# Attention steps grouped in rounds of two, with three rotating PSUM pairs and one 1024-column exponential per step

## The edit

Steps are taken two at a time. A round issues scores x2 (each followed by its side work), two max passes, then `weighted_v` x2 of the same round, where before `weighted_v` lagged by a step. Scores and max passes share three PSUM pairs in rotation; after step 44 scores use two of them and all weight preparation the third. One exponential of 1024 columns replaces two of 512. VectorE's chores are moved between steps, and on VectorE a max reduction now stands after the addition of its step.

```diff
+ROUND = 2
+ROUNDS = UNITS * STEPS // ROUND
+LATE = 22 * ROUND
+LATE_TURNS = [1, 3, 5, 7]
+LOW_RANK_STEPS = [LATE, LATE + 4]
+WFC_STEPS = [2, 3, 4, 5]
+WP_STEPS = [9, 10, 11, 12]
...
+def passes_of(r):
+    first = PASSES + LEAD + ROUND * r
+    return [(n // PASSES, n % PASSES) for n in range(first, first + ROUND) if n < UNITS * PASSES]
+def score_pair(n):
+    return (n // ROUND + n % ROUND) % 3 if n < LATE else n % 2
+def max_pair(n):
+    k = n - PASSES - LEAD
+    if k < 0:
+        return 1 + n % 2
+    return (k // ROUND + 2) % 3 if k % ROUND == 0 else k // ROUND % 3
...
-        WFC_BANKS = [sc[:, 1, :], sc[:, 2, :], sc[:, 3, :], sc[:, 1, :]]
-        WP_BANKS = [sc[:, 2, :], sc[:, 3, :], sc[:, 1, :], sc[:, 2, :]]
+        WFC_BANKS = [spare[g % 2] for g in range(4)]
+        WP_BANKS = [spare[g % 2] for g in range(4)]
...
# row_max
+                k = n - PASSES - LEAD
+                if k >= 0 and k % ROUND == 1:
+                    pe.wait_ge(probs_ready, k // ROUND * ROUND + 1)
+                elif k >= 0:
+                    pe.wait_ge(maxed, n)
...
# scores
+                if n < LATE:
+                    if n % ROUND == 0 and n > 0:
+                        pe.wait_ge(probs_ready, n)
+                    elif n % ROUND == 1:
+                        pe.wait_ge(maxed, PASSES + LEAD + n // ROUND * ROUND - 1)
+                elif n == LATE:
+                    pe.wait_ge(maxed, UNITS * PASSES)
+                else:
+                    pe.wait_ge(probs_ready, n - 1)
...
# wfc_transposes, wp_transposes
-                if g == 3:
-                    pe.wait_ge(w_split, 1)
+                if g >= 2:
+                    pe.wait_ge(w_split, g - 1)
...
-                if g < 3:
-                    pe.wait_ge(w_split, g + 2)
+                if g < 2:
+                    pe.wait_ge(w_split, g + 3)
                 else:
-                    pe.wait_ge(wp_copied, 1)
+                    pe.wait_ge(wp_copied, g - 1)
...
+            for r in range(ROUNDS):
+                u, first = ROUND * r // STEPS, ROUND * r % STEPS
+                passes = passes_of(r)
+                for t in range(first, first + ROUND):
                     scores(u, t)
+                    beside_scores(u, t)
+                for v, j in passes:
+                    row_max(v, j)
...
+                for t in range(first, first + ROUND):
+                    weighted_v(u, t)
...
# exponentials on ScalarE
+                nc.scalar.activation(probs[:, t % RING, :], pairs[:, score_pair(n), :, :].rearrange("p b n -> p (b n)"),
+                                     ACT.Exp, scale=float(D) ** -0.5).then_inc(probs_ready, 1)
...
# chores on VectorE, by (unit, step)
-                      (3, 0): lambda: wfc_combine(range(0, 4)), (3, 1): lambda: wfc_combine(range(4, 8)),
-                      (3, 2): lambda: wp_thresholds(1), (3, 3): lambda: wp_below(1), (3, 5): lambda: wfc_split(0),
-                      (3, 6): lambda: wfc_split(1), (3, 7): lambda: wfc_split(2), (3, 8): lambda: wp_above(1),
-                      (3, 9): lambda: first_sums(0), (3, 10): lambda: wfc_split(3),
+                      (2, 13): lambda: wfc_combine(range(0, 4)), (3, 1): lambda: wfc_combine(range(4, 8)),
+                      (3, 2): lambda: wp_thresholds(1), (3, 3): lambda: wfc_split(0),
+                      (3, 4): lambda: wfc_split(1), (3, 5): lambda: wfc_split(2), (3, 6): lambda: wfc_split(3),
+                      (3, 7): lambda: wp_below(1), (3, 8): lambda: wp_above(1), (3, 9): lambda: first_sums(0),
```

More of the change, by code:

```diff
@@ L53 @@
 WARM_UP = 16
-LOW_RANK_STEPS = [3 * STEPS - 3, 3 * STEPS - 2, 3 * STEPS - 1, 3 * STEPS]
-WFC_STEPS = [4, 5, 6, 9]
-WP_STEPS = [10, 11, 12, 13]
+ROUND = 2
[5 more added lines that the diff above has]
+WP_STEPS = [9, 10, 11, 12]
 SQUARES_ON_POOL = [(f, jj) for f in range(HALVES) for jj in range(JJ)][:-1]
@@ L129, in last_in_bank @@
     return max(i for i in range(len(BANKED)) if i % FRONT_RING == b) + 1
-def ahead(u, t):
-    passes = [(u + 1 + (LEAD + t) // PASSES, (LEAD + t) % PASSES)]
-    return [(v, j) for v, j in passes if v < UNITS]
+def passes_of(r):
[8 more added lines that the diff above has]
+    return (k // ROUND + 2) % 3 if k % ROUND == 0 else k // ROUND % 3
 def layer_kernel(nc, x, xT, wq, wkv, wo, fast_bT, w_fc, w_proj, uT, v_lr, gate, tables, ident_in, out):
@@ L254, in layer_kernel @@
         y2 = y1
-        sc = ps("sc", [P, 4, CHUNK])
-        trio = ps("trio", [P, 3, CHUNK])
+        pairs = ps("pairs", [P, 3, 2, CHUNK])
+        side_bank = ps("side", [P, CHUNK])
         ob = ps("ob", [P, CHUNK])
[L259 to L266, removed]
-        WFC_BANKS = [sc[:, 1, :], sc[:, 2, :], sc[:, 3, :], sc[:, 1, :]]
-        WP_BANKS = [sc[:, 2, :], sc[:, 3, :], sc[:, 1, :], sc[:, 2, :]]
-        SCALE_BANK = sc[:, 3, :]
+        side = side_bank[:, :]
+        FRONT_BANKS = [pairs[:, 0, 0, :], pairs[:, 0, 1, :], side, ob[:, :]]
+        spare = [pairs[:, 2, i, :] for i in range(2)]
+        OUT_BANKS = [[side[:, i * HID:(i + 1) * HID] for i in range(QT)], [spare[1][:, 0:HID], ob[:, 0:HID]]]
+        X1T_BANKS = [spare[1], side]
+        UP_BANKS = [pairs[:, 1, 0, :], pairs[:, 1, 1, :], spare[0], pairs[:, 0, 0, :]]
+        DOWN_BANKS = [[pairs[:, 0, 1, i * HID:(i + 1) * HID] for i in range(QT)], OUT_BANKS[1]]
+        RANK_BANKS = [spare[j // 2 % 2][:, j % 2 * HID:(j % 2 + 1) * HID] for j in range(JT)]
+        WFC_BANKS = [spare[g % 2] for g in range(4)]
+        WP_BANKS = [spare[g % 2] for g in range(4)]
+        SCALE_BANK = spare[0]
         kv_loaded, gates_loaded = sem("kv_loaded"), sem("gates_loaded")
@@ L299, in layer_kernel @@
         factor_done, gated_done, part_done = [sem(n) for n in ("factor_done", "gated_done", "part_done")]
-        fbv_ready, bv_done, rank_ready, wfc_done, wfc_turned, w_rounded, w_split = [
-            sem(n) for n in ("fbv_ready", "bv_done", "rank_ready", "wfc_done", "wfc_turned", "w_rounded", "w_split")]
+        fbv_ready, bv_done, rank_ready, wfc_combined, wfc_turned, w_rounded, w_split = [
+            sem(n) for n in ("fbv_ready", "bv_done", "rank_ready", "wfc_combined", "wfc_turned", "w_rounded", "w_split")]
         wp_done, wp_turned, wp_copied, scale_ready, scale_copied = [
@@ L322, in add_exponentials @@
             if t == 1:
-                eng.wait_ge(probs_ready, 2 * n + hd + 1)
+                eng.wait_ge(probs_ready, n + 1)
                 if u >= 2:
@@ L494, in row_max @@
                 n = u * PASSES + j
-                if n >= 2:
+                k = n - PASSES - LEAD
[3 more added lines that the diff above has]
+                    pe.wait_ge(maxed, n)
+                elif n >= 2:
                     pe.wait_ge(maxed, n - 1)
@@ L505, in row_max @@
                 keys = slice(j // TILES * CHUNK, (j // TILES + 1) * CHUNK)
-                banks, kv = MAX_PAIRS[j % 2], u % KVH
+                banks, kv = pairs[:, max_pair(n), :, :], u % KVH
                 nc.tensor.matmul(banks[:, 0, :], qa[0:D, u, 0, queries], ka[0:D, kv, keys], start=True, stop=True)
@@ L517, in scores @@
                     pe.wait_ge(q_split, UNITS)
+                if n < LATE:
[5 more added lines that the diff above has]
+                    pe.wait_ge(maxed, UNITS * PASSES)
+                elif n == LATE + 1:
+                    pe.wait_ge(probs_ready, n - 1)
+                else:
+                    pe.wait_ge(probs_ready, n - 1)
                 for hd in range(2):
@@ L520, in scores @@
                         pe.wait_ge(front_copied, max(last_in_bank(hd), count_to(("qb", 0, hd))))
[L522 to L526, removed]
+                    bank = pairs[:, score_pair(n), hd, :]
+                    nc.tensor.matmul(bank, ka[:, kv, keys], qa[:, u, hd, :], start=True, stop=False)
+                    mm = nc.tensor.matmul(bank, kb[:, kv, keys], qb[:, u % 2, hd, :], start=False, stop=True)
+                mm.then_inc(scores_ready, 1)
             def weighted_v(u, t):
                 n, kv = u * STEPS + t, u % KVH
-                pe.wait_ge(probs_ready, 2 * (n + 1))
+                pe.wait_ge(probs_ready, n + 1)
                 if t == 0 and u == 0:
@@ L575, in low_rank @@
                 pe.wait_ge(maxed, UNITS * PASSES)
+                if js[0] > 0:
+                    pe.wait_ge(wfc_combined, 1)
                 for j in js:
                     u_tile = u_stacks[j // NAT_TILES][:, j % NAT_TILES * P:(j % NAT_TILES + 1) * P]
-                    mm = nc.tensor.matmul(sc[:, j // 2, (j % 2) * HID:(j % 2 + 1) * HID], u_tile, v_stack,
-                                          start=True, stop=True)
+                    mm = nc.tensor.matmul(RANK_BANKS[j], u_tile, v_stack, start=True, stop=True)
                 mm.then_inc(rank_ready, 1)
@@ L583, in wfc_transposes @@
                 h, q = g // 2, g % 2
-                pe.wait_ge(wfc_done, 1)
-                if g == 3:
-                    pe.wait_ge(w_split, 1)
+                pe.wait_ge(wfc_combined, 2)
```

(116 more changed lines are left out.)

## What the kernel has to compute

```python
qg = x @ Wq;  q, gate = qg[..., :512], qg[..., 512:]
k, v = x @ Wk, x @ Wv                      # 8 query heads, 2 KV heads, D = 64
q, k = rope(q), rope(k)                    # first 16 of 64 dimensions
attn = softmax(q @ k.T / sqrt(64))         # 2048 keys per batch
out = ((attn @ v) * silu(gate)) @ Wo
x = layernorm(x + out)
h = bitlinear(x, w_fc) + g * (x @ v_lr.T @ fast_b.T @ u.T)
r = relu(h)
return layernorm(x + bitlinear(r * r, w_proj))
# bitlinear: weights rounded to -1, 0, 1, times the mean |w| of each row
```

## Where the time went without the edit

| what | us |
|---|---|
| time, median of 3 (lowest to highest) | 269.24 (268.13 to 269.29) |
| span of the profiled execution, slowest core | 266.2 |
| PE busy / DVE busy / ACT busy / POOL busy | 246.8 / 211.1 / 132.4 / 124.3 |
| start of the scores of one step to the next, with a max pass, at 122.84 | 2.58 |
| the same without a max pass or side work, at 190.30 | 2.15 |
| ACT ACTIVATE `probs` 128x512, mean of 128 | 0.596 |
| DVE TENSOR_REDUCE `maxp`, mean of 64 | 1.218 |
| DVE TENSOR_TENSOR `acc` 128x512, mean of 56 | 0.976 |

### Profiler output for the unedited kernel

How to read it: one execution, slowest core, us unless ns; L and a number is a source line. 1 busy time by engine, 2 the same in 40 slices (tenths; PEclk the granted TensorE clock), 3 DMA queues, 4 the chain that set the end, 5 groups by cost and what they waited for, 6 DMA issues and landing times.

```text
span 266.2 us, 3567 instructions; the slowest of 8 cores (261.1 to 266.2 us)
## 1 busy us (share of the span) xinstructions
PE 246.8 (93%) x1234; PEld 142.2 (53%) x1234; DVE 211.1 (79%) x300; ACT 132.4 (50%) x248; POOL 124.3 (47%) x112
## 2 busy tenths in 40 slices
PE   5898989999999799999999999999999988999890
PEld 5676777865444343444353434355446535388890
DVE  1157969486789996699999979988799595589675
ACT  0367877654536335343544533454554367563160
POOL 5036466523444513446943444955345484536130
PEclk9799999999999979999999999999999997999998
DMA  5991000150000020000000200000100000000001
GB/s 99 238 249 57 0 4 0 31 161 1 0 1 2 0 79 0 0 2 1 0 0 0 82 0 0 0 0 10 71 1 2 0 0 0 1 2 0 0 22 59
DMA packets 6209, 7.85 MB, mean 29 GB/s; under 512 B 704, under 2 KB 4688, under 8 KB 6192
## 3 DMA queue, kind: packets, MB, share of 16 engines
q1 hardware_dynamic: 5392, 7.03, 9.6%
q10 hardware_dynamic: 800, 0.59, 1.0%
HBM read 7.10 MB, written 0.52 MB: 29 GB/s over the span
## 4 chain that ended last, share of the span: by engine, by line
PE 76%; DVE 10%; DMA 4%; issue 4%; POOL 2%; ACT 2%; SPq 0%; ACTq 0%; POOLq 0%; DVEq 0%
PE ob L537 24%; PE trio L524 16%; PE trio L525 11%; PE sc L507 8%; DMA xT_sb<-in_xT 4%; PE trio L406 4%; PE ob L406 2%; DVE maxp L1243 2%; PE trio L547 2%; DVE q_low L1327 2%; DVE e_sb L1308 1%; POOL k_stack L1050 1%; PE sc L630 1%; DVE xT_sb L1290 1%; PE trio L489 1%
## 5 line engine op out<-in xcount | busy, mean ns | idle before, releaser
L878 ACT ACTIVATE probs<-trio 128x512 f32<-128x512 f32 x128 | 69.8, 596 | 83.9 <-PE trio L525 83.7
L331 POOL TENSOR_TENSOR acc<-acc,probs 128x512 f32<-128x512 f32 x56 | 74.4, 1329 | 74.0 <-ACT probs L878 73.9
L1243 DVE TENSOR_REDUCE maxp<-sc 128x2 f32<-128x1024 f32 x64 | 76.8, 1218 | 20.6 <-PE sc L508 20.1
L537 PE MATMUL ob<-probs,v_sb 128*64 128x512 f32 x256 | 69.4, 621 | 0.0
L331 DVE TENSOR_TENSOR acc<-acc,probs 128x512 f32<-128x512 f32 x56 | 54.7, 976 | 9.9 <-ACT probs L878 9.4
L524 PE MATMUL trio<-qa,kab 128*128 128x512 f32 x128 | 58.2, 455 | 2.1 <-ACT probs L878 2.1
L524 PEld LDWEIGHTS trio<-qa,kab 128*128 128x128 f32 x128 | 24.4, 191 | 56.6 <-ACT probs L878 38.2
L525 PE MATMUL trio<-qb,kab 128*128 128x512 f32 x128 | 51.6, 403 | 0.0
L507 PE MATMUL sc<-kab,qa 64*128 64x512 f32 x64 | 30.1, 488 | 0.5 <-DVE maxp L1243 0.5
L508 PE MATMUL sc<-kab,qa 64*128 64x512 f32 x64 | 30.0, 487 | 0.0
L525 PEld LDWEIGHTS trio<-qb,kab 128*128 128x128 f32 x128 | 24.7, 193 | 3.0
(11 more groups left out here) (192 smaller groups left out, 358.6 us busy)
## 6 DMA issues: line engine op xcount, KB each, us to landing
xT_sb<-in_xT SPq DMA_DIRECT2D x3, 512.0 KB, 13.0
w_nat<-in_w_fc SPq DMA_DIRECT2D x2, 512.0 KB, 4.2
w_nat<-in_w_proj SPq DMA_DIRECT2D x2, 512.0 KB, 3.7
xT_sb<-in_xT SPq DMA_DIRECT2D x2, 256.0 KB, 9.0
wqg_sb<-in_wq SPq DMA_DIRECT2D x2, 256.0 KB, 9.7
wqg_sb<-in_wq SPq DMA_DIRECT2D x1, 512.0 KB, 14.8
wo_sb<-in_wo SPq DMA_DIRECT2D x1, 512.0 KB, 14.8
xT_sb<-in_x SPq DMA_DIRECT2D x2, 256.0 KB, 2.8
```

Source lines behind the costliest of these rows:

```text
L331: eng.tensor_tensor(total, total, part, ALU.add).then_inc(summed, 1)
L537: mm = nc.tensor.matmul(ob[hd * D:(hd + 1) * D, :], v_sb[:, t, kv * D:(kv + 1) * D], probs[:, t % RING, hd * CHUNK:(hd + 1) * CHUNK], star ...
L878: nc.scalar.activation(probs[:, t % RING, hd * CHUNK:(hd + 1) * CHUNK], SCORE_BANKS[hd], ACT.Exp, scale=float(D) ** -0.5).then_inc(probs_r ...
L1243: nc.vector.tensor_reduce(maxp[:, u % 2, column:column + PASSES + 1:PASSES], MAX_PAIRS[j % 2], AX_X, ALU.max).then_inc(maxed, 1)
```

## Expected

It took TensorE as the limit in the attention steps, with VectorE just as full in many stretches. 269.2 us less 4 for fewer passages plus 7.5 lost in the last 20 steps gave about 273 us, between 264 and 280.

## Timing with the edit

Slower: a run takes 8.4% more time than it did.

The changed kernel took 290.56 us (median of 4 runs, 290.10 to 293.13), the kernel before 269.23 us in the same comparison; the ratio is 1.084, 95% interval 1.078 to 1.089. It is slower by 21 us. Some executions ran longer at a lower granted clock on one die, two of the four of experiment 4 among them; the ratios leave them out, while a median given in us holds all executions of its kernel.

What follows compares the result with a forecast made beforehand.

Steps and rivals of the forecast that it cites:

- Fewer passages between shapes of matmul, 0.5 us less per round: TensorE, 22 rounds with max passes: passages between scores, max pass and weighted sum made once, not twice; 0.5 us less each.
- the 0.1 to 0.2 us that were to be given back for the second max pass: Rounds with max passes: the second max pass waits for the round's first exponential, returning 0.1 to 0.2 us per round.
- the 7 to 8 us that were forecast: TensorE's saving from fewer passages over 22 rounds with max passes, 7 to 8 us, before allowing for VectorE.
- VectorE is full in about half of these rounds, so only 4 us of that become a gain: Rounds with max passes: VectorE's work doesn't shrink and fills about half of them, so 4 us gain is counted.
- The last 20 steps lose 7 to 8 us: Last 20 steps: showing exponentials and side work waiting for VectorE's chores of the same round lose 7 to 8 us.
- the wait for the w_fc split: Last w_fc transposes, step 5: wait for a split behind step 4's addition and reciprocal; TensorE stands about 2.5 us.
- that for the w_proj chore: First w_proj transposes, step 9: wait for the chore of step 8; TensorE stands about 3 us.
- that for the combine of w_fc: First w_fc transposes, step 2: wait for a combine at step 1, about 1 us.
- Exponentials show in the last 20 steps wherever no side work covers them, 1 us in all: Last 20 steps: weighted sums no longer lag, so uncovered exponentials cost about 0.2 us in some rounds, 1 us in all.
- The front and the tail keep their time: The front and the FFN tail were claimed to keep their time.

Runs made afterwards that it cites:

- experiment 4: Weighted sums issued one round behind, ScalarE's output copy moved too, against the changed kernel: 283.49 and 286.62 us, median 289.20 us with two longer executions; no ratio.

## Looking back

### Why the prediction was wrong

The main cause of the measured 21 us is the order in which the changed kernel places its work. VectorE does the chores of a step ahead of its max reduction; the weight transposes of the last unit stand directly behind the chores that they wait for; and the weighted sums no longer lag, so what ScalarE does shows. With the reduction put first the kernel took 280.6 us instead of 290.6, with the transposes a round later 282.6, with both 272.1, and with the weighted sums a round behind as well 264.8 us: 25.8 us in all, more than the whole loss. The rounds, the three pairs and the wide exponentials were in all of these kernels, so they are not what made it slower. They aren't free: with all three orders mended TensorE still stood 13.6 us for max reductions, 0.5 us in the kernel before, and that takes up nearly all of what it saves: over the first 44 steps TensorE's busy time fell from 118.6 to 106.0 us, the stretch only from 120.3 to 119.2 us. In all, rounds of two with these orders make the kernel 1.6% faster than it was.

Point by point:

- **Fewer passages between shapes of matmul, 0.5 us less per round.** Right. A round without chores took 4.6 us where two steps had taken 5.14 us; the 0.1 to 0.2 us that were to be given back for the second max pass don't show in it. Over the first 44 steps TensorE's busy time fell from 118.6 to 111.4 us, the 7 to 8 us that were forecast.
- **VectorE is full in about half of these rounds, so only 4 us of that become a gain.** This step failed, and it is the one that turned the sum. The 44 steps took 131.3 us instead of 120.3: 11 us lost instead of 4 gained. It treated a full VectorE as a limit that stays where it was, by comparing work with the length of a round, and put TensorE's waits for it at nothing. The work did fit (114 us busy in 131 us). What mattered was the order within it. In the kernel before, a step on VectorE was reduction, addition, chores; in the changed one the chores stand ahead of the reduction, and the prediction passed over this. With chores of 1 to 4 us in the way, TensorE stood 20.5 us for reductions, before 0.5 us. With only the chores moved behind the reduction, the stretch took 121.7 us; with the addition moved as well, 120.8 us. The first max pass of a round needs the bank of the last reduction of the round before. In a round without chores only about 4 us of other matmuls lie between (eight of scores, 2.05 us, and eight of weighted sums, 1.94 us). A round's two reductions and two additions, taken at their shortest, fill 2 x 1.21 + 2 x 0.68 = 3.8 us, and by this estimate a chore ahead of the second reduction comes on top.
- **The last 20 steps lose 7 to 8 us.** Right in kind, too small: 9.4 us on the slowest core, 11.0 us between the medians of the cores (55.7 and 66.7). The terms: the wait for the w_fc split was put at 2.5 us and was 1.58; that for the w_proj chore was put at 3 us and was 4.29, since the addition took 1.80 us there and not 1.25; that for the combine of w_fc was put at 1 us and was 0.2. With the transposes a round later this stretch fell from 66.5 to 59.7 us.
- **Exponentials show in the last 20 steps wherever no side work covers them, 1 us in all.** Mis-sized. The weighted sums waited 3.8 us for exponentials, and one wait alone was 2.94 us: the square roots of the first layer norm make ScalarE load its table and load it back in front of an exponential, and a weighted sum of the same round stood for it. The timeline of ScalarE (ACT) after:

```profile
238.54 1.28 ACT L945 ACT_TABLE_LOAD   x1
239.84 0.29 ACT L945 ACTIVATE std<-var_eps 128x1 f32<-128x1 f32 x2
240.15 1.28 ACT L919 ACT_TABLE_LOAD   x1
241.44 1.02 ACT L919 ACTIVATE probs<-pairs 128x1024 f32<-128x1024 f32 x1
```

The kernel before has the same two loads, and on its slowest core scores waited 2.14 us for the exponential behind them; with all three orders mended it was 1.54 us. Given back on top of the other two orders, the lag was worth 7.4 us: 4.5 us in these steps, and 1.6 us in the first 44 and 1.3 us in the tail, where the prediction put the missing lag at nothing. The Trainium skill, page "ScalarE: Activation LUTs", section "Table sets: the hidden batching unit", says that exp and then sqrt means two loads; the trace agrees. The section "What ACT_TABLE_LOAD costs" of that page puts a load at about 1.28 us and the drain with it at 1.38 us; the load is 1.28 us here too, but from the first load to the exponential only 2.9 us pass, with the roots in between. By that page's figures two switches would be about 5.3 us, an estimate; the measurement decides.
- **The clock was left out.** The prediction has no term for it. After a stand of a few us TensorE ran at half its clock for a while: 0.50 granted in the stretch from 229.2 to 235.8 us, around the 4.29 us wait, and the eight matmuls behind it took 3.68 us instead of 1.94. Behind the 2.94 us wait it was 0.50 again, from 242.8 to 246.1 us. Over the last 20 steps the granted clock was 0.90, before 0.97. The Trainium skill, page "TensorE: Matmul & The Clock Gate", Part 1, describes an idle state at 1.2 GHz and a busy one at 2.4 GHz and says that activity releases the throttle; the trace agrees, with 0.50 of 2.4 GHz granted behind the waits and 1.00 again after some matmuls. So a wait of a few us has to be priced above its length.
- **The front and the tail keep their time.** Right within 1.5 us: 55.5 and 33.3 us before, 56.9 and 33.6 us after.

What stays open: how much of the remaining 13.6 us of waits for reductions comes from the new PSUM plan itself, in which a max pass can't start before the last reduction is done, and how much from the chores that still stand between the two reductions of a round. VectorE is 93% busy in that stretch. One of the waits, 3.74 us at step 44, has a chore ahead of the last reduction that in the kernel before came after all of them. None of this was tested alone.

### What to carry to other kernels

When work is grouped into larger rounds, the engine that hands buffers back must do that first in each step and its chores last: here that order alone was worth 9.9 us of 290.6. Price a regrouping by the longest chain from "buffer filled" to "buffer free" through the other engine's program order, not only by the busy time of each engine. Work that feeds a wait belongs a full round ahead of it, and a consumer that lags by a round hides a part of what the producer does in between, such as a table load: here the lag was worth 7.4 us.

### What the runs showed of the hardware

- The passage between shapes of matmul has a price. A plain round of eight score matmuls, two max passes and the weighted sums of two steps took 4.6 us, and the same matmuls in two steps of the kernel before, with a weighted sum after each max pass, 5.14 us.
- One exponential of 1024 columns took 1.02 us and two of 512 columns, issued together, 1.09 us; the wide form saves little, and ScalarE wasn't the limit in either kernel.
- Behind a stand of 2.94 us TensorE's granted clock was 0.50: four matmuls of a weighted sum took 1.80 us there, 1.08 us elsewhere.
- GpSimd's additions, the same 56 instructions, took 1.57 us on average after the change, 1.33 us before and 1.46 us with the three orders mended. Why was not tested.
